# Down projection cut into eight units by halves of the width, its weight laid out and loaded in that order, and x loaded ahead of every weight

### Which function is being tuned?

```python
xn = _layernorm(x)                                # [8, 4096, 1024]
# recurrent part: x @ W_in, a scan over the sequence, @ W_out
s = _L0_attn_ref(xn, W_in, W_xp, W_B, W_C, W_out, D, A_log)
# feed-forward part, 4 experts that share Wi [4096, 1024] and Wo [1024, 4096],
# each with a rank-4 addition, the best two of them weighted by w:
base = einsum('bsd,fd->bsf', xn, Wi)
lora = einsum('bser,efr->bsef', einsum('bsd,erd->bser', xn, A), B)
h    = relu(base[:, :, None, :] + lora)
out  = einsum('bse,bsed->bsd', w, einsum('bsef,df->bsed', h, Wo))
return x + s * silu(out)
```

### What does the change do?

The down stage of a step becomes 8 units `u` of 128 tokens by half of the output width (512), 32 matmuls and one PSUM bank each; units 0 to 3 take the left half of the width for the four token blocks, units 4 to 7 the right half. The second weight is laid out on the host so that pieces 0 to 3 are the left half and 4 to 7 the right half, and it is loaded in 8 pieces of half the size. SiLU and the store of its result go by unit too (64 of 128x512 in place of 32 of 128x1024), over four half buffers. In step 0 units 0 to 3 first take blocks 0 to 15, then 16 to 31. The transposes, gate and prelude of the next step stand behind units 1, 2, 3 and 5. At the start the constants `cc` and the four x blocks are issued first, and the weight queue waits for the third x block before its first issue; the rank-4 weights `Bst` come after six WiT pieces. In the up stage of step 0 group 1 does its first block before it waits for the prelude.

```diff
-    wot_d = din("wo_t", [FF, DM])
+    wot_d = din("wo_t", [8 * 128, 8 * 512])
...
-                x_load(0)
-                x_load(1)
                 with nc.allow_non_contiguous_dma("constants"):
                     e.dma_start(out=cc[:], in_=cst_d).then_inc(cc_in, 16)
+                    for b in range(4):
+                        x_load(b)
                     e.dma_start(out=idb[:], in_=idb_d).then_inc(idb_in, 16)
-                    x_load(2)
-                    x_load(3)
...
+                e.wait_ge(x_in[2], 16)
                 wit_load(0)
                 wit_load(1)
                 e.dma_start(out=wga[:], in_=wga_d).then_inc(wga_in, 16)
+                for k in range(2, 6):
+                    wit_load(k)
                 e.dma_start(out=Bst1[:], in_=bstk_d).then_inc(bst_in, 16)
                 e.dma_start(out=Bst2[:], in_=bstk_d).then_inc(bst_in, 16)
-
-                e.wait_ge(x_in[3], 16)
-                for k in range(2, 32):
+                for k in range(6, 32):
                     wit_load(k)
-                for q in range(4):
-                    e.dma_start(out=WoT.rearrange("p (fc m) -> p fc m", m=1024)[:, 8 * q:8 * q + 8, :],
-                                in_=wot_v[:, 8 * q:8 * q + 8, :]).then_inc(wo_in[q], 16)
+                for q in range(8):
+                    e.dma_start(out=WoT[:, q * 4096:(q + 1) * 4096],
+                                in_=wot_d[q * 128:(q + 1) * 128, :]).then_inc(wo_in[q], 16)
...
                         elif g == 1:
-                            e.wait_ge(pre_done, 1)
+                            e.wait_ge(gate_done, 1)
...
+                            if early and j == 1:
+                                e.wait_ge(pre_done, 1)
-                            if g and j == (3 if early else 2):
+                            if g and j == 2:
                                 e.wait_ge(u1_done, gg)
                                 low_rank(gg - 1, Bst2, False)
...
-                    parts = [(p, 0, NF) for p in range(4)]
+
+                    parts = [(0, 0, 24), (1, 0, 24), (0, 24, NF), (1, 24, NF), (2, 0, NF), (3, 0, NF)]
                     if s == 0:
 
-                        parts = [(0, 0, 16), (1, 0, 16), (0, 16, NF), (1, 16, NF), (2, 0, NF), (3, 0, NF)]
-                    for p, f0, f1 in parts:
-                        b0 = 2 * p
+                        parts = [(u, 0, 16) for u in range(4)] + [(u, 16, NF) for u in range(4)]
+                    parts += [(u, 0, NF) for u in range(4, 8)]
+                    for u, f0, f1 in parts:
+                        h, p = divmod(u, 4)
...
                             if s == 0 and p == 0 and fc % 8 == 0:
-                                e.wait_ge(wo_in[fc // 8], 16)
-                            if p == 0 and fc == 8:
+                                e.wait_ge(wo_in[4 * h + fc // 8], 16)
+                            if u == 0 and fc == 10:
                                 e.wait_ge(u1_done, NG * (s + 1))
                                 low_rank(NG * (s + 1) - 1, Bst2, False)
...
-                            for h in range(2):
-                                i = e.matmul(bank(b0 + h), hw[:, fc * T + p * 128:fc * T + (p + 1) * 128],
-                                             WoT[:, fc * 1024 + h * 512:fc * 1024 + (h + 1) * 512],
-                                             start=(fc == 0), stop=(fc == NF - 1))
+                            i = e.matmul(bank(u), hw[:, fc * T + p * 128:fc * T + (p + 1) * 128],
+                                         WoT[:, h * 16384 + fc * 512:h * 16384 + (fc + 1) * 512],
+                                         start=(fc == 0), stop=(fc == NF - 1))
```

More of the change, by code:

```diff
@@ L166, in sem, with gth @@
         return es.enter_context(nc.semaphore(name))
+    def gth(n):
+        return gt[n % 4 // 2][:, n % 2 * 512:n % 2 * 512 + 512]
     def table(e, setid):
@@ L183, in build_program @@
         wa_in = [sem(f"wa_in{i}") for i in range(16)]
-        wo_in = [sem(f"wo_in{i}") for i in range(4)]
+        wo_in = [sem(f"wo_in{i}") for i in range(8)]
         x_in = [sem(f"x_in{i}") for i in range(4)]
         xnT_out = sem("xnT_out")
-        g_out = [sem("g_out0"), sem("g_out1")]
+        g_out = [sem(f"g_out{i}") for i in range(4)]
         xn2_in = [sem("xn2_in0"), sem("xn2_in1")]
@@ L226, in xnT_store, with g_store @@
                     e.dma_start(out=xnT_d[s], in_=xnT[s % 2][:]).then_inc(xnT_out, 16)
-                def g_store(i):
-                    e.wait_ge(sl_done, i + 1)
-                    e.dma_start(out=g_d[i * 128:(i + 1) * 128, :], in_=gt[i % 2][:]).then_inc(g_out[i % 2], 16)
+                def g_store(n):
+                    s, h, p = n // 8, n // 4 % 2, n % 4
+                    e.wait_ge(sl_done, n + 1)
+                    e.dma_start(out=g_d[(4 * s + p) * 128:(4 * s + p + 1) * 128, h * 512:(h + 1) * 512],
+                                in_=gth(n)).then_inc(g_out[n % 4], 16)
                 def end_load(i):
@@ L263, in _ @@
                         e.dma_start(out=xnT[1][:], in_=xnT_d[1]).then_inc(xn2_in[1], 16)
-                    g_store(4 * s)
+                    for u in range(4):
+                        g_store(8 * s + u)
                     if s + 1 < NS:
@@ L269, in _ @@
                         x_load(4 * (s + 2) + 1)
[L270 to L275, removed]
+                    for u in range(4, 8):
+                        g_store(8 * s + u)
+                for k in range(4):
+                    e.wait_ge(g_out[k], 16 * 2 * NS)
+                e.wait_ge(dn_mm, 8 * NS)
                 e.wait_ge(hw_done, NG * NS)
@@ L293, in _ @@
                 wtl_v = wintl_d.rearrange("(kc p) m -> p kc m", p=128)
-                wot_v = wot_d.rearrange("(fc p) m -> p fc m", p=128)
                 wout_v = wout_d.rearrange("(kc p) m -> p kc m", p=128)
@@ L333, in _ @@
                     win_load(k)
-                e.wait_ge(dn_mm, 4 * NS)
+                e.wait_ge(dn_mm, 8 * NS)
                 for q in range(2):
@@ L354, in gate @@
                     if s:
-                        e.wait_ge(sl_done, 4 * (s - 1) + 1)
+                        e.wait_ge(sl_done, 8 * (s - 1) + 1)
                     else:
@@ L368, in prelude @@
                     if s:
-                        e.wait_ge(sl_done, 4 * (s - 1) + 2)
+                        e.wait_ge(sl_done, 8 * (s - 1) + 3)
                     for b in range(4):
@@ L407, in wpro @@
                         e.wait_ge(fold_done, KC)
-                        e.wait_ge(sl_done, 4 * (NS - 1) + 2)
+                        e.wait_ge(sl_done, 8 * (NS - 1) + 4)
                     for kc in range(KC):
@@ L444, in _ @@
                             e.wait_ge(pre_done, s + 1)
-                            e.wait_ge(sl_done, 4 * (s - 1) + 2)
+                            e.wait_ge(sl_done, 8 * (s - 1) + 4)
                         elif s:
-                            e.wait_ge(sl_done, 4 * s)
+                            e.wait_ge(sl_done, 8 * s)
                         elif g == 1:
-                            e.wait_ge(pre_done, 1)
+                            e.wait_ge(gate_done, 1)
                         early = s == 0 and g == 1
@@ L469, in _ @@
                             low_rank(gg, Bst1, True)
-                    parts = [(p, 0, NF) for p in range(4)]
+                    parts = [(0, 0, 24), (1, 0, 24), (0, 24, NF), (1, 24, NF), (2, 0, NF), (3, 0, NF)]
                     if s == 0:
-                        parts = [(0, 0, 16), (1, 0, 16), (0, 16, NF), (1, 16, NF), (2, 0, NF), (3, 0, NF)]
-                    for p, f0, f1 in parts:
-                        b0 = 2 * p
+                        parts = [(u, 0, 16) for u in range(4)] + [(u, 16, NF) for u in range(4)]
+                    parts += [(u, 0, NF) for u in range(4, 8)]
+                    for u, f0, f1 in parts:
+                        h, p = divmod(u, 4)
                         if f0 == 0:
-                            if p < 2:
+                            if u < 4:
                                 e.wait_ge(v_done, NG * s + 7)
@@ L481, in _ @@
                                 if s + 1 < NS:
-                                    e.wait_ge(fm_done, 4 * (s + 1) + 2 * (p - 1))
+                                    e.wait_ge(fm_done, 4 * (s + 1) + u - 3)
                                 else:
@@ L486, in _ @@
                             if s == 0 and p == 0 and fc % 8 == 0:
-                                e.wait_ge(wo_in[fc // 8], 16)
-                            if p == 0 and fc == 8:
+                                e.wait_ge(wo_in[4 * h + fc // 8], 16)
+                            if u == 0 and fc == 10:
                                 e.wait_ge(u1_done, NG * (s + 1))
                                 low_rank(NG * (s + 1) - 1, Bst2, False)
-                            if p == 0 and fc % 4 == 0:
+                            if u == 0 and fc % 4 == 0:
                                 e.wait_ge(hw_done, NG * s + fc // 4 + 1)
```

(66 more changed lines are left out.)

### Where does the old version spend its time?

The page is one execution under the profiler, slowest core; times in us unless marked ns, Lnnn a source line. Parts: engine busy times, 40 slices in busy tenths (PEclk is TensorE's granted clock), DMA queues, the critical chain, the costliest instruction groups (busy, mean ns, idle before and its releaser), DMA issues.

```text
span 1782.4 us, 25598 instructions; the slowest of 8 cores (1779.2 to 1782.4 us)
## 1 busy us (share of the span) xinstructions
PE 1724.7 (97%) x8977; PEld 763.5 (43%) x9152; DVE 972.9 (55%) x1259; ACT 446.6 (25%) x671; POOL 46.5 (3%) x84
## 2 busy tenths in 40 slices
PE   4969999999999999999999999999999999999998
PEld 2324444444444444444444544444444444444443
DVE  3721631733615506327225067786869595959595
ACT  2202222222222222222222123231313131313130
POOL 5000000000000000000002100000000000000000
PEclk9989999999999999999999999999999999999999
DMA  9992102011021020110159771304040404040302
GB/s 186 176 149 83 36 15 81 24 72 38 11 83 36 13 83 24 39 57 24 60 107 154 142 146 30 144 3 164 1 166 1 166 1 165 2 153 13 119 25 95
DMA packets 44638, 137.62 MB, mean 77 GB/s; under 512 B 4960, under 2 KB 5088, under 8 KB 42464
## 3 DMA queue, kind: packets, MB, share of 16 engines
q1 hardware_dynamic: 26208, 100.79, 16.2%
q0 software_dynamic: 18304, 35.18, 12.8%
HBM read 129.18 MB, written 41.94 MB: 96 GB/s over the span
## 4 chain that ended last, share of the span: by engine, by line
PE 96%; issue 1%; DMA 1%; another core or an unknown queue 1%; DVE 0%; ACT 0%; SPq 0%; DVEq 0%; ACTq 0%
PE ps L534 25%; PE ps L460 25%; PE ps L504 25%; PE ps L567 12%; PE ps L384 2%; PE ps L545 2%; DMA gt<-x 1%; PE ps L410 1%; PE ps L348 1%; PE ps L398 0%; PE ps L427 0%; PE ps L362 0%; PE ps L419 0%; PE ps L373 0%
## 5 line engine op out<-in xcount | busy, mean ns | idle before, releaser
L460 PE MATMUL ps<-xnT,WiT 128*128 128x512 bf16 x1993 | 460.8, 381 | 6.7 <-ACT w2r L609 2.2
L534 PE MATMUL ps<-xnT,W_in 128*128 128x512 bf16 x2000 | 462.8, 380 | 3.5 <-issue 1.3
L504 PE MATMUL ps<-WoT,hw 128*128 128x512 bf16 x1999 | 449.7, 382 | 11.8 <-DMA WoT<-wo_t 8.9
L504 PEld LDWEIGHTS ps<-WoT,hw 128*128 128x128 bf16 x2048 | 198.6, 98 | 247.1 <-issue 19.7
L460 PEld LDWEIGHTS ps<-xnT,WiT 128*128 128x128 bf16 x2048 | 191.8, 98 | 245.6 <-issue 32.4
L534 PEld LDWEIGHTS ps<-xnT,W_in 128*128 128x128 bf16 x2048 | 189.3, 98 | 238.8 <-issue 29.0
L879 DVE TENSOR_TENSOR hw<-u,w1r 128x2048 bf16<-128x2048 bf16 x64 | 78.4, 1225 | 318.5 <-ACT u L663 318.5
L567 PE MATMUL ps<-W_out,ych 128*128 128x512 bf16 x1001 | 221.1, 379 | 1.2
L663 ACT ACTIVATE u<-ps 128x2048 bf16<-128x2048 f32 x64 | 120.1, 1877 | 259.8 <-PE ps L384 259.8
L885 DVE SCALAR_TENSOR_TENSOR vv<-ps,w2r 128x2048 bf16<-128x2048 f32 x64 | 146.6, 2291 | 30.6 <-PE ps L384 30.3
L567 PEld LDWEIGHTS ps<-W_out,ych 128*128 128x128 bf16 x1024 | 100.2, 98 | 119.2
(11 more groups left out here) (87 smaller groups left out, 696.2 us busy)
## 6 DMA issues: line engine op xcount, KB each, us to landing
xnT<-xnT SPq DMA_DIRECT2D x16, 1024.0 KB, 6.5
g_scr<-gt SPq DMA_DIRECT2D x32, 512.0 KB, 2.7
gld<-g_scr SPq DMA_DIRECT2D x32, 512.0 KB, 3.8
xl<-x SPq DMA_DIRECT2D x32, 512.0 KB, 4.9
out<-xl SPq DMA_DIRECT2D x32, 512.0 KB, 3.0
xld<-x SPq DMA_DIRECT2D x30, 512.0 KB, 5.9
WiT<-wi_t POOLq DMA_DIRECT2D x32, 256.0 KB, 25.0
WoT<-wo_t POOLq DMA_DIRECT2D x4, 2048.0 KB, 75.3
```

Source lines behind the costliest of these rows:

```text
L460: i = e.matmul(P[g % 2][:, j * 512:(j + 1) * 512], WiT[:, c:c + 128], x[:, kc * T:(kc + 1) * T], start=(kc == 0), stop=(kc == KC - 1))
L504: i = e.matmul(bank(b0 + h), hw[:, fc * T + p * 128:fc * T + (p + 1) * 128], WoT[:, fc * 1024 + h * 512:fc * 1024 + (h + 1) * 512], start= ...
L534: i = e.matmul(bank(XZ[q % 3]), W_in[:, c:c + 128], x[:, kc * T:(kc + 1) * T], start=(kc == 0), stop=(kc == KC - 1))
```

### How fast was the old version?

| | before |
|---|---|
| median time of 3 runs | 1783.39 us (1783.3 to 1785.31) |
| the profiled execution's own time | 1783.95 us |
| its span, slowest of the 8 cores | 1782.4 us (1779.2 to 1782.4) |
| TensorE busy | 1724.7 us, 97% |
| VectorE, ScalarE, GpSimd busy | 55%, 25%, 3% |
| chain that ended last | PE 96%, issue 1%, DMA 1% |
| TensorE idle before down matmuls (L504) | 11.8 us, 8.9 of it for DMA WoT |
| TensorE idle before up matmuls (L460) | 6.7 us, 2.2 of it for ScalarE w2r |
| x to SBUF (xld), 512 KB | 5.9 us from issue to landing |
| WiT piece, 256 KB / WoT piece, 2048 KB (as written) | 25.0 / 75.3 us from issue to landing |

### What was predicted before the run?

The prediction took TensorE, busy 97% of the span, to bound the kernel, with its losses almost all in the first 177 us. It summed 1783.4 - 18.5 (down stage) - 3 (start) = 1762 us, range 1756 to 1769.

### What happened to the run time?

The kernel now needs 0.62% less time.

The changed kernel takes 1772.55 us (median) against 1783.47 us, a ratio of 0.9938 with a 95% interval of 0.9925 to 0.9951. It is faster by 10.9 us, where 21.5 were forecast, and lies above the stated range of 1756 to 1769. The profiled execution spans 1770.4 us against 1782.4. Two of the changed kernel's five executions, in which one die ran at a lower clock, are left out of the ratio; the other three took 1771.59, 1771.94 and 1772.55 us.

What follows compares the result with a forecast made beforehand.

Steps and rivals of the forecast that it cites:

- Down stage of step 0: Second-weight matmuls of the first step: four units on the left half remove waits, winning 18.5 of 19.7 us lost.
- The start: Loads and first up groups before the down stage: x issued first and groups reordered, a gain of about 3 us.
- One block of group 1 ahead of the prelude: Up stage of step 0: a block of matmuls done before the prelude wait, worth about 2 us.
- Later steps: Steps after step 0: TensorE has nearly no idle time and as many matmuls, so nothing was counted.

### Why was the prediction right in direction and wrong in size?

**The main cause.** The units with the split weight did about what was forecast; the new start, forecast to win 3 us, took back 9.2 of the 21.1 us won in the down stage. The new order put the rank-4 weights behind six pieces of the first weight. They landed at 36.6 us, VectorE scales them in program order ahead of the gating (the choice of experts and their weights), the gating began at 37.5 us and not at 26.6, TensorE stood 11.4 us before the prelude, and the down stage of step 0 began at 104.8 us, not at 95.6. With the former start and the new units the kernel took 1766.24 us, against 1772.55 for both. With the rank-4 loads alone moved ahead of four of the six pieces it took 1767.35 us, and with the two scalings alone moved behind the gating, no load changed, the third up group began at 44.2 us in place of 58.1.

**Down stage of step 0: right in mechanism.** The forecast was 18.5 us won of the 19.7 that the stage lost against later steps (81.0 against 61.3 us). It took 59.9 us, 21.1 less, without a wait and at full clock. Part of that is due to its late beginning. With the former start it began at 94.0 us, waited 2.8 us for the last piece, and took 64.6 us, so 16.4 us less: the units by themselves are worth 2 us less than forecast. The kernel then gained 17.5 us. The forecast that TensorE wants the last piece about 38 us into the stage held: it was 35.9 us.

**The start: the step that failed.** The forecast was a gain of 3 us, with the rank-4 weights landing "near 26 us" behind six weight pieces, so that the gating would start no earlier than before and cost nothing. They landed at 36.6, the gating started 11 us later than before, and the start lost 9.2 us. The forecast gave no working for the 26 us and named no other traffic than the six pieces. But between 12.1 and 24.3 us the next two x blocks and the store of the transposed x, 1.10 MB on the other hardware queue, were moved at the same time, and the weights' queue got a share of 57% and moved 0.93 MB. With these transfers held back it got 99.7%, moved 1.54 MB, and the rank-4 weights landed at 29.3 us; the kernel took 1766.21 us. So 7.3 of the 10.6 us by which the landing was misjudged are this sharing; the other 3.3 are missing even with the stream alone. The Trainium skill, DMA: Bandwidth & Descriptors, section "Issuing engines are not separate DMA queues", says that transfers issued by different engines run on the same 16 DMA engines and interleave. By that rule bytes of both queues must be counted ahead of a landing; the trace agrees, with 57.0% and 35.5% side by side.

The order of VectorE's work is the other half of this step. With only the scaling moved behind the gating, the third up group began at 44.2 us against 48.95 before, so the rest of the new start was worth 4.7 us there (3.1 against the 47.3 us of the variant with the new units and the former start), as much as was forecast. The first up matmuls began only 2.4 us earlier (24.3 us against 26.7), since TensorE also waited 5.3 us for the gate weight, which lay behind two weight pieces.

**One block of group 1 ahead of the prelude: about right by itself, but lost to the gap.** The forecast had this block of 8 matmuls, done while ScalarE copies the prelude's result, as worth about 2 us. From the end of ScalarE's last copy of the prelude to the first rank-4 addition it was 2.1 us before (39.15 to 41.26) and 1.7 after (48.55 to 50.23), so 0.4 us. The block still ended after that copy, since its 8 matmuls ran at half clock, 3.4 us in place of 1.7. They came behind 11.35 us in which TensorE was idle, and the granted clock over them, from 46.7 to 50.3 us, was 0.50, the lower of its two levels (1.2 of 2.4 GHz). With the rank-4 weights loaded early there was no idle gap before the prelude, and only 0.25 us stood between the copy and the rank-4 addition (40.84 to 41.09), so there the block won 1.9 us. The Trainium skill, TensorE: Matmul & The Clock Gate, section "What's actually happening", gives 1.2 GHz as the clock of an idle TensorE; the trace agrees, with 0.43 us a matmul here and 0.22 from the third group on.

**Why the start could not have won much in any case.** The forecast added a gain of the start to that of the down stage. They don't add once the last piece of the second weight is the limit. Behind that piece stand 104 matmuls and the next step's prelude, 24 us at full clock. Before, the down stage ended at 176.6 us; 21.5 us less is 155.1, which is just the old landing at 131.1 us plus 24, with nothing left for a later landing or a lower clock. On the slowest core the piece landed between 131.1 and 135.1 us in all seven kernels that were measured (before, the whole change, and five variants). In the four variants whose third up group began at 50.7, 48.8, 47.3 and 44.2 us in place of 58.1, it landed at 134.5, 134.9, 132.6 and 135.1, and the down stage ended at 158.8, 160.8, 158.6 and 162.2. Each is the landing plus 24 us plus what the matmuls behind the wait lost in clock (0.2, 1.8, 1.8 and 3.0 us), to 0.2 us. An earlier up stage bought a longer wait for the weight (1.4, 3.6, 2.8 and 8.1 us). With the old four units the same new start was hidden altogether: 1784.40 against 1783.69 us.

Why the piece landed later in these four than in the whole change (131.4) is open. Two things in the traces bear on it, and no run separates them. Within one kernel the landing differs from core to core (128.4 to 132.4 us in the whole change), and where it is the limit the slowest core is one where it came late. And the stores of the down stage's result, on the same 16 DMA engines, begin at 111.4 to 116.0 us in these four and at 123.4 in the whole change.

**Later steps: right.** Nothing was counted there, and nothing is there. The profiled span less the end of step 0's down stage is 1605.6 to 1605.9 us in all seven kernels.

### What carries over to other kernels?

Before moving a load back, look up what its consumer does next in program order: here VectorE sat idle for 19.7 us for a small weight, and the gating behind it with it, though the weight's own use was later. When you work out a landing time from the bytes ahead, count every queue's bytes in that window, not only those of the issuing queue. And where two early gains share one stream, don't add them: take the later of "work ready" and "last piece landed".

### What was unexpected of the hardware?

- Two queues shared the DMA engines 57.0% to 35.5% between 12.1 and 24.3 us, though the weight stream had been issued first, from 10.85 us on, and the two x blocks from 11.6 and the store at 19.8 us; here the long stream got no precedence over single transfers issued later.
- The end of the weight stream hardly moved with the order at its start. Before, two pieces went out at 1.6 us and the other thirty from 19.6 on; with the new start alone, all from 10.7 us on. It ended at 131.1 and 133.0 us, and at 131.4 with the new start and the new layout together.
- A wait behind which the clock fell cost more than itself. Behind waits for the last weight piece of 6.00, 3.46 and 2.67 us the next 40, 26 and 40 matmuls took 3.0, 1.8 and 1.8 us more than at full clock (granted clock 0.75, 0.77 and 0.84 over them); behind one of 1.24 us, at a granted clock of 1.00, 26 took 0.2 more. So the kernel whose up stage was earliest lost 9.0 us at this place, and the one that came just in time 1.4.
